# Prologue of a fused two-layer graph network: deeper x buffers, a new order of y products, edge codes and histogram steps, and two gathered blocks instead of one

**Trace summary.** The page is one execution under the profiler, slowest core; times in us unless marked ns, Lnnn a source line. Parts: engine busy times, 40 slices in busy tenths (PEclk is TensorE's granted clock), DMA queues, the critical chain, the costliest instruction groups (busy, mean ns, idle before and its releaser), DMA issues.

```text
span 5445.9 us, 87214 instructions
## 1 busy us (share of the span) xinstructions
PE 4278.3 (79%) x30238; PEld 3646.2 (67%) x30238; DVE 2817.9 (52%) x7211; ACT 2311.8 (42%) x4231; POOL 3059.7 (56%) x3235
## 2 busy tenths in 40 slices
PE   5566878778878888878888778888788787787887
PEld 5555667666667676767676767676666666676766
DVE  4544545555545555555555555555455555455537
ACT  2344444444444444344444444444444444444424
POOL 4544555555556555565555555555555555555551
PEclk8666898989899898989897989898988898898989
DMA  7233444444445454535454545444444445454546
GB/s 212 80 88 91 125 124 127 120 129 119 130 114 144 111 144 110 142 111 142 111 140 118 133 116 133 120 130 124 124 127 121 128 119 133 115 142 115 138 119 154
DMA packets 1004902, 683.89 MB, mean 126 GB/s; under 512 B 805646, under 2 KB 844940, under 8 KB 1004081
## 3 DMA queue, kind: packets, MB, share of 16 engines
q1 hardware_dynamic: 806699, 289.30, 21.9%
q0 software_dynamic: 104896, 219.42, 14.6%
q10 hardware_dynamic: 92870, 169.50, 10.1%
HBM read 497.94 MB, written 179.87 MB: 124 GB/s over the span
## 4 chain that ended last, share of the span: by engine, by line
PE 38%; another core or an unknown queue 28%; ACT 19%; issue 8%; DVE 4%; DVEq 0%; ACTq 0%
ACT stream_a_sb L1015 14%; PE stream_psa L1410 13%; PE stream_psw L1416 7%; PE stream_pse L1401 7%; PE stream_pse L1393 6%; ACT stream_hid L946 4%; PE stream_psw L1453 1%; PE stream_psw L1454 1%; PE stream_psw L1455 1%; DVE stream_col L1128 1%; PE stream_psw L1494 1%; PE stream_pse L1416 0%; ACT L959 0%; DVE ring L1338 0%
## 5 line engine op out<-in xcount | busy, mean ns | idle before, releaser
L916 POOL DMA_INDIRECT ring<-y,ring x2495 | 2378.8, 953 | 1756.0 <-PE stream_pse L1401 872.4
L1015 ACT CAST stream_a_sb<-stream_psa 98x512 fp8e3<-98x512 f32 x3125 | 1736.5, 589 | 2522.0 <-remote 1652.9
L1410 PE MATMUL stream_psa<-stream_col,stream_row 128*98 128x256 f16 x6250 | 1274.9, 308 | 935.0 <-ACT stream_a_sb L1015 637.5
L1410 PEld LDWEIGHTS stream_psa<-stream_col,stream_row 128*98 128x98 f16 x6250 | 743.6, 139 | 1225.9 <-issue 985.6
L1106 DVE TENSOR_TENSOR ring<-stream_pse,ring 128x384 f32<-128x384 f32 x1000 | 487.0, 487 | 1782.6 <-PE stream_pse L1401 989.8
L1416 PE MATMUL stream_psw<-stream_strip,stream_z 128*128 128x256 fp8e3 x9130 | 1347.2, 280 | 25.9 <-issue 19.9
L1401 PE MATMUL stream_pse<-w1b,ring 128*128 128x128 f32 x6250 | 1132.7, 315 | 96.3 <-issue 78.1
L1401 PEld LDWEIGHTS stream_pse<-w1b,ring 128*128 128x128 f32 x6250 | 957.8, 220 | 152.7 <-issue 116.8
L1128 DVE TENSOR_TENSOR stream_col<-stream_psa,stream_twin 128x1536 f16<-128x1536 f16 x1250 | 1016.0, 815 | 0.1
L1416 PEld LDWEIGHTS stream_psw<-stream_strip,stream_z 128*128 128x128 f16 x9130 | 912.6, 100 | 143.6 <-issue 36.0
L1393 PEld LDWEIGHTS stream_pse<-stream_seg,stream_hid 128*128 128x128 f32 x6250 | 861.1, 216 | 10.5 <-issue 4.9
(11 more groups left out here) (209 smaller groups left out, 1648.8 us busy)
## 6 DMA issues: line engine op xcount, KB each, us to landing
A<-stream_a_sb ACTq DMA_DIRECT2D x625, 245.0 KB
stream_strip<-A SPq DMA_DIRECT2D x1862, 80.0 KB
ring<-in_ea_blocks_dram SPq DMA_DIRECT2D x625, 160.0 KB
ring<-y,ring POOLq DMA_INDIRECT x2500
stream_yg<-y,ring POOLq DMA_INDIRECT x625
prologue_xt<-in_xT_dram SPq DMA_DIRECT2D x14, 448.0 KB
y<-prologue_ysb SPq DMA_DIRECT2D x14, 448.0 KB
out_dram<-stream_hid ACTq DMA_DIRECT2D x24, 256.0 KB, 3.5
```

The lines of the kernel that those rows point to most:

```text
L916: nc.gpsimd.indirect_dma_start(out=yg[s.c % YR][:, t, :], out_offset=None, in_=h.y, in_offset=bass.IndirectOffsetOnAxis(ap=idx[s.c // (PH ...
L1015: nc.scalar.copy(a_sb[n % AR][0:RW, j, :], psa[BANK[j]][0:RW, :], saturate=False).then_inc(a_out, 1)
L1410: last = nc.tensor.matmul(psa[BANK[j]][0:RW, e * LOS:(e + 1) * LOS], row1[s.c % 2][:, 2 * j + e, :], col1[s.c % 2][:, 2 * j + e, :], start ...
```

**Starting point.**

| what | value |
|---|---|
| time, median of 3 runs | 4218.32 us (4206.1 to 4218.94) |
| span of the profiled execution | 5445.9 us |
| PE, DVE, ACT, POOL busy in the span | 79%, 52%, 42%, 56% |
| first code turned (PE) | 31.73 us |
| rows of the windows known (DVE, `prologue_at`) | 49.66 us |
| first instruction of the stream on DVE | 154.96 us |

**Task.**

```python
# layer 0: edge network, sum by destination, gated update, residual and norm
msg_in   = concat([x[src], edge_attr_64])            # 400000 edges, x is 12500 x 128
messages = relu(msg_in @ W1.T + b1) @ W2.T + b2
agg      = segment_sum(messages, dst)
x        = layernorm(x + gru_gates(agg, x))          # Wih, bih, Whh, bhh
# layer 1: mean of the neighbours, root term, residual and norm
mean     = segment_sum(x[dst], src) / max(degree(src), 1)
out      = layernorm(x + mean @ weight + x @ root_weight + bias)
```

**Modification.** Six x buffers instead of two, loaded as three pairs of tiles with one transfer each; three y buffers instead of two. Two y products run before the first counting step, four between the turned codes (before codes 0, 1, 4 and 8), and the last eight behind quads 1 to 5. Three of the four counting steps move behind codes 3, 7 and 12, and the steps of the histogram behind all codes. VectorE makes the edge codes ahead of the second one-hot step and the segment keys behind the window rows. The folded weights come behind quad 7. Two blocks of y rows are gathered in the prologue. Window, mask and one-hot buffers share memory now.

```diff
+XB = 6
-Y_EARLY = 4
+Y_EARLY = 6
+YB = 3
+Y_BEFORE = {0: 2, 1: 3, 4: 4, 8: 5}
+Y_AFTER = {1: (6,), 2: (7, 8), 3: (9, 10), 4: (11, 12), 5: (13,)}
+COUNTS = {3: 1, 7: 2, 12: 3}
+FOLD = 7
-AHEAD = 1
+AHEAD = 2
...
-        xt = [m.sb(f"xt{k}", [D, TC]) for k in range(2)]
-        ysb = [m.sb(f"ysb{k}", [P, NT, D]) for k in range(2)]
+        xpair = [m.sb(f"xt{k}", [D, 2 * TC]) for k in range(XB // 2)]
+        xt = [xpair[k // 2][:, k % 2 * TC:(k % 2 + 1) * TC] for k in range(XB)]
+        ysb = [m.sb(f"ysb{k}", [P, NT, D]) for k in range(YB)]
...
-        oh_lo = [m.sb(f"oh_lo{k}", [SR, SQ, P], fp16) for k in range(2)]
+        room = [m.sb(f"room{k}", [P, SQ * P // 2]) for k in range(2)]
+        oh_lo = [room[k][0:SR].bitcast(fp16).rearrange("p (t w) -> p t w", w=P) for k in range(2)]
-        wnd = [m.sb(f"wnd{k}", [P, P, 2]) for k in range(8)]
+        wnd = [room[0][:, k * 2 * P:(k + 1) * 2 * P].rearrange("p (e s) -> p e s", s=2) for k in range(8)]
...
             def load_x(k):
-                if k >= 2:
-                    sp.wait_ge(y_ready, 2 * (k - 1))
-                if k < NC:
-                    sp.dma_start(xt[k % 2][:], h.xT[:, k * TC:(k + 1) * TC]).then_inc(xt_in[k % 2], 16)
+                if k % 2 == 0 and k < NC:
+                    if k >= XB:
+                        sp.wait_ge(y_ready, 2 * (k - XB + 2))
+                    sp.dma_start(xpair[k // 2 % (XB // 2)][:], h.xT[:, k * TC:(k + 2) * TC]).then_inc(xt_in[k // 2 % (XB // 2)], 16)
...
-            load_x(0)
-            sp.wait_ge(src_in, 64)
-            load_x(1)
+            for k in range(XB):
+                load_x(k)
+            for k in range(2):
+                store_y(k)
+            load_x(XB)
             for n in range(EP):
+                if n in Y_BEFORE:
+                    store_y(Y_BEFORE[n])
+                    load_x(Y_BEFORE[n] + XB - 1)
                 store_e(n)
-            for k in range(Y_EARLY):
-                store_y(k)
-                load_x(k + 2)
...
-            y_copy(0)
+            for k in range(2):
+                y_copy(k)
...
             for n in range(EP):
+                if n in Y_BEFORE:
+                    y_copy(Y_BEFORE[n])
                 e_copy(n)
-            for k in range(1, Y_EARLY):
-                y_copy(k)
...
-                if q + Y_EARLY < NC:
-                    y_copy(q + Y_EARLY)
+                for k in Y_AFTER.get(q, ()):
+                    y_copy(k)
...
             sample_digits()
-            for q in range(2):
+            onehots_of(0)
+            edge_codes()
+            for q in range(1, 4):
                 onehots_of(q)
-            edge_codes()
-            for q in range(2, 4):
-                onehots_of(q)
-            segment_keys()
             histogram()
             running_sum()
             first_edges()
             window_rows()
+            segment_keys()
             keys_inside()
             for q in range(QUADS):
                 keys(q)
                 if q == 5:
                     block_places()
-                if q == QUADS - 2:
+                if q == FOLD + 1:
                     folded_weights()
...
-            y(0)
+            for k in range(2):
+                y(k)
             pe.wait_ge(masks, 7)
-            for q in range(2):
-                count(q)
+            count(0)
             pe.wait_ge(c1_ready, 1)
             pe.wait_ge(lo_ready, 1)
             for n in range(EP):
+                if n in Y_BEFORE:
+                    y(Y_BEFORE[n])
                 turn_codes(n)
-                if n == 3:
-                    count(2)
-                if n == 6:
-                    count(3)
-                if n == 7:
-                    halves()
-                if n == 8:
-                    rows_before()
-                if n == 9:
-                    turn_first()
-            for k in range(1, Y_EARLY):
-                y(k)
+                if n in COUNTS:
+                    count(COUNTS[n])
+            halves()
+            rows_before()
+            turn_first()
             pe.wait_ge(e_out, EP)
             for q in range(QUADS):
                 turn_windows(q)
                 if q >= 1:
                     degrees(q - 1)
-                if q + Y_EARLY < NC:
-                    y(q + Y_EARLY)
-                if q == QUADS - 3:
+                for k in Y_AFTER.get(q, ()):
+                    y(k)
+                if q == FOLD:
                     pe.wait_ge(given, 96)
```

More of the change, by code:

```diff
@@ L198, in prologue @@
         iota98 = m.sb("iota98", [P, 4 * P])
-        wnd = [m.sb(f"wnd{k}", [P, P, 2]) for k in range(8)]
+        wnd = [room[0][:, k * 2 * P:(k + 1) * 2 * P].rearrange("p (e s) -> p e s", s=2) for k in range(8)]
         far = lo[:, 0:4 * P]
-        mask = [m.sb(f"mask{k}", [P, 3, 4 * P], fp16) for k in range(2)]
+        mask = [room[1][:, k * 6 * P:(k + 1) * 6 * P].bitcast(fp16).rearrange("p (k n) -> p k n", k=3) for k in range(2)]
         deg2 = h.deg_own
@@ L207, in prologue @@
         base, low = m.sb("base", [1, BLOCKS]), m.sb("low", [1, BLOCKS])
-        rel, clamped = m.sb("rel", [1, BLOCKS]), m.sb("clamped", [1, BLOCKS])
-        fits = m.sb("fits", [1, BLOCKS])
+        rel, fits = room[1][0:1, 12 * P:12 * P + BLOCKS], room[1][0:1, 12 * P + BLOCKS:12 * P + 2 * BLOCKS]
+        clamped = room[0][0:1, 16 * P:16 * P + BLOCKS]
         okays = m.sb("okays", [1, 1])
@@ L218, in prologue @@
         psh, psm = m.ps("psh"), m.ps("psm")
-        xt_in, src_in, dst_in = m.sems("xt_in", 2), m.sem("src_in"), m.sem("dst_in")
+        xt_in, src_in, dst_in = m.sems("xt_in", XB // 2), m.sem("src_in"), m.sem("dst_in")
         samples_in, dst_col_in, w_in, kept_in, given = m.sem("samples_in"), m.sem("dst_col_in"), m.sem("w_in"), m.sem("kept_in"), m.sem("given")
         iotas, masks, w1b_zero = m.sem("iotas"), m.sem("masks"), m.sem("w1b_zero")
-        y_ready, y_out, y_stored = m.sem("y_ready"), m.sem("y_out"), m.sems("y_stored", 2)
+        y_ready, y_out, y_stored = m.sem("y_ready"), m.sem("y_out"), m.sems("y_stored", YB)
         hi_ready, c1_ready, lo_int, lo_ready = m.sem("hi_ready"), m.sem("c1_ready"), m.sem("lo_int"), m.sem("lo_ready")
@@ L251, in load_x @@
             def load_x(k):
-                if k >= 2:
-                    sp.wait_ge(y_ready, 2 * (k - 1))
-                if k < NC:
-                    sp.dma_start(xt[k % 2][:], h.xT[:, k * TC:(k + 1) * TC]).then_inc(xt_in[k % 2], 16)
+                if k % 2 == 0 and k < NC:
+                    if k >= XB:
+                        sp.wait_ge(y_ready, 2 * (k - XB + 2))
+                    sp.dma_start(xpair[k // 2 % (XB // 2)][:], h.xT[:, k * TC:(k + 2) * TC]).then_inc(xt_in[k // 2 % (XB // 2)], 16)
             def store_y(k):
                 sp.wait_ge(y_out, 2 * k + 2)
-                sp.dma_start(h.y_rows[k], ysb[k % 2][:]).then_inc(y_stored[k % 2], 16)
+                sp.dma_start(h.y_rows[k], ysb[k % YB][:]).then_inc(y_stored[k % YB], 16)
             def store_e(n):
@@ L288, in _ @@
                 store_y(k)
-                load_x(k + 2)
+                load_x(k + XB - 1)
             sp.wait_ge(sums, 3)
@@ L294, in _ @@
             sp.wait_ge(kept_in, 16 * (len(h.weights) + 1))
-            sp.wait_ge(y_stored[0], 16 * ((NC + 1) // 2))
-            sp.wait_ge(y_stored[1], 16 * (NC // 2))
+            for k in range(YB):
+                sp.wait_ge(y_stored[k], 16 * len(range(k, NC, YB)))
             sp.wait_ge(moved, 16)
@@ L306, in y_copy @@
             def y_copy(k):
-                if k >= 2:
-                    act.wait_ge(y_stored[k % 2], 16 * (k // 2))
+                if k >= YB:
+                    act.wait_ge(y_stored[k % YB], 16 * (k // YB))
                 for n, (a, b) in enumerate(halves_of):
                     act.wait_ge(y_ready, 2 * k + n + 1)
-                    nc.scalar.copy(ysb[k % 2][:, a:b, :], psy[n][:, 0:(b - a) * D].rearrange("p (j d) -> p j d", d=D)
+                    nc.scalar.copy(ysb[k % YB][:, a:b, :], psy[n][:, 0:(b - a) * D].rearrange("p (j d) -> p j d", d=D)
                                    ).then_inc(y_out, 1)
@@ L403, in _ @@
                 nc.gpsimd.indirect_dma_start(
-                    out=wnd[t % 8][:].rearrange("p e s -> p (e s)"), out_offset=None, in_=h.E_wnd,
+                    out=wnd[t % 8].rearrange("p e s -> p (e s)"), out_offset=None, in_=h.E_wnd,
                     in_offset=bass.IndirectOffsetOnAxis(ap=at[:, t:t + 1], axis=0)).then_inc(wnd_in[t % 8], 16)
-            for k in range(2):
-                pool.wait_ge(y_stored[k], 16 * ((NC + 1 - k) // 2))
+            for k in range(YB):
+                pool.wait_ge(y_stored[k], 16 * len(range(k, NC, YB)))
             pool.wait_ge(h.idx_in[0], 16)
@@ L572, in y @@
             def y(k):
-                pe.wait_ge(xt_in[k % 2], 16 * (k // 2 + 1))
+                pe.wait_ge(xt_in[k // 2 % (XB // 2)], 16 * (k // XB + 1))
                 for n, (a, b) in enumerate(halves_of):
@@ L577, in y @@
```

(2 more changed lines are left out.)

**Predicted.** GpSimd was taken to set the end where the change acts. 18 - 10 - 2 = 6 us off, and 2 more from the stream, gave 4218 - 8 = 4210 us, range 4190 to 4230.

**Effect.** New time over old: 1.0018, so close to no change.

The changed kernel takes 4215.32 us, the median of 22 runs (4208.44 to 4225.28). The kernel before takes 4207.29 us in 22 runs beside it (4198.21 to 4218.94). The ratio is 1.0018, 95% interval 1.0011 to 1.0024: the change costs about 8 us.

A forecast was written before the change was run, and what follows sets the result against it.

The forecast's parts named there:

- the gain, put at 18 us: Window gathers to first y gather: about 15 of 16.6 us of GpSimd's waits for TensorE and 3 us more go.
- the later start of the window gathers, put at 10 us: Code stage: gathers wait for code stores queued on SP behind moved x and y tiles, 7.2 MB; start 10 us later.
- The bound: Prologue's window gathers: GpSimd sets the end where the change acts; gathers and issue gaps need 60.6 us, run 79.9 us.
- Two blocks gathered ahead, put at 2 us of cost: Prologue's end: five more y gathers, 1.25 us each, add 6 us, mostly hidden; 2 us counted in the sum.
- about 4 of the 6 us: Prologue's end: share of the added y gathers hidden by GpSimd's slack behind VectorE's tail and weights folded earlier.
- The 2 us hoped for from the stream: Stream after the prologue: 2 us more off, added to the 6 us.
- The strongest way to the other side: Code stage: code stores, copied through three buffers, queue behind x and y; gathers start 30 us later, time 4230 us.

**Why the prediction was wrong.**

The change was forecast to take 8 us off, to 4210 us. It adds 8 us: 4207.29 us before, 4215.32 us after, ratio 1.0018 (1.0011 to 1.0024). The time lies inside the range that was given, but on the other side of the kernel before. That the number comes within 5.3 us is luck: the 4218 us it was taken from is the median of three runs, 11 us above the 4207.29 us of 22. Two steps of the sum failed: the gain, put at 18 us, measured 5.8 us, and the later start of the window gathers, put at 10 us, measured 15.3 us.

**The main cause.** The changed kernel reads x further ahead and stores y earlier, in the stage in which the edge codes are turned and stored. In that stage the DMA engines are then full, the code stores land late, their ring of three buffers stalls ScalarE, and the window gathers, which need all codes stored, start at 73.39 us instead of 58.10 us. The stretch from 30 to 50 us shows it, in the kernel before (a second trace of it, from an execution of 4202.8 us) and after (the last two columns are DMA share and GB/s):

```profile
30.00:50.00 20.00, 14.54 (x174) 12.29 (x171) 18.67 (x15) 7.06 (x12) 7.77 (x11) 1.00 0.61 152
```

```profile
30.00:50.00 20.00, 12.33 (x135) 11.33 (x133) 15.50 (x5) 7.30 (x12) 3.16 (x4) 0.85 1.00 318
```

The engines are busy for less time than before in all columns but ScalarE's, and the transfers fill the stretch. ScalarE's waits for code stores in the first 80 us show the hold-up (us in total, times, longest), before and after:

```profile
ACT prologue_ek L328 <- DMA E<-prologue_ek: 2.3, 1, 2.3
```

```profile
ACT prologue_ek L338 <- DMA E<-prologue_ek: 16.3, 4, 6.8
```

ScalarE's last code copy comes at 66.70 us instead of 51.05 us, and from there to the first window gather it is 6.7 us, against 7.1 us before: the whole delay is there before the last copy. With only the x tiles 6 to 11 read behind the codes, and all else as changed, the gathers start at 63.06 us, 10.33 of the 15.29 us earlier, and the kernel takes 4206.96 us, ratio 0.9998 (0.9989 to 1.0007): no loss that can be measured is left. Giving half of the code stores a queue of their own, with the same bytes in the stage, leaves it: 4218.19 us, ratio 1.0020 (1.0011 to 1.0029). What the y stores and y products between the codes add was not measured by themselves. With them behind the codes too the gathers start at 59.28 us, and the last wait ahead of them is then for VectorE's window rows, which the change puts behind all codes.

**The bound: right, and wider than said.** The prediction held that GpSimd sets the end where the change acts. It does, and its y gathers then set the pace of the stream. In the second trace of before and in that of after, from the first y gather to the start of the last one, it is 3928.95 and 3931.99 us. So the 9.47 us by which the first y gather comes later (140.22 us against 130.75 us) are not made up.

**The gain of 18 us: wrong, 5.8 us.** The prediction took 16.6 us of GpSimd's waits for TensorE and 3.17 us ahead of the first y gather from one trace whose execution, at 5445.9 us, was 29% longer than the timed 4218 us; that difference stood beside the rows and was not used. In an execution of 4202.8 us these waits are 11.1 and 0.65 us, and with nothing changed but a second block gathered ahead the first is 10.8 us. That x read ahead removes such waits was right: the change leaves 4.1 us of them. But a window gather takes 1007 ns in the mean instead of 964. From the first window gather's start to the last one's it is 5.47 us shorter (65.58 us against 71.05 us), and the pause ahead of the first y gather is 0.35 us shorter: 5.8 us in all.

**The later start, put at 10 us: the right mechanism, too small at 15.3 us.** The prediction counted 7.2 MB of moved tiles and set the idle DMA share against them. The stage did use that share, which rose from 0.61 to 1.00 between 30 and 50 us, but the code chain is not fed by bytes alone: each code copy waits for the store three copies earlier. Such a store (KB of each, median us from issue to landing, first 80 us) took, before and after:

```profile
E<-prologue_ek SPq DMA_DIRECT2D x12, 128.0 KB, 2.1
E<-prologue_ek POOLq DMA_DIRECT2D x12, 128.0 KB, 3.2
```

```profile
E<-prologue_ek SPq DMA_DIRECT2D x12, 128.0 KB, 5.0
E<-prologue_ek POOLq DMA_DIRECT2D x12, 128.0 KB, 5.3
```

The sum of bytes against idle share left out what one small store pays beside the large transfers.

**Two blocks gathered ahead, put at 2 us of cost: no cost.** The kernel before with two blocks ahead takes 4209.52 us, ratio 1.0002 (0.9993 to 1.0011); the change with one block ahead keeps the loss, at 4214.49 us, ratio 1.0015 (1.0006 to 1.0024). The same gathers stand in one chain on GpSimd on either side of the prologue's end. The reason that was given did not hold, though: about 4 of the 6 us were to hide behind VectorE's tail, but the stream's first work comes 20.0 us after the start of the last window gather instead of 13.7 us, so nothing is hidden there. The 2 us hoped for from the stream did not come either: the stretch from the first y gather to the last is 3.0 us longer. The kernel before with two blocks ahead has 3931.48 us there too, so single traces show no gain and no clear cost.

**The sum.** Between the second trace of before and that of after, the first y gather comes 15.3 - 5.5 - 0.3 = 9.5 us later, where 18 - 10 had been forecast to come out 8 us earlier; the medians differ by 8.0 us. The strongest way to the other side named this cause, with a start 30 us later; half of that was enough, since the gain set against it was only a third of the 18 us.

**What to carry to other kernels.**

Before waits are read as a gain, set the span of the profiled execution beside the timed runs; where they differ by a quarter, take another trace or count such waits as an upper bound. Prefetched tiles are not free in a stage that passes small stores through a short ring: look at the DMA share of that stage, and at the time from issue to landing of the small transfers. Here it was enough, to lose the loss, to leave the code stage the first six x tiles and read the next six behind it; none of the kernels measured here is clearly faster than the one before.

**What the runs showed of the hardware that was not expected.**

The code stores of 128 KB on SP's queue took 2.1 us at the median at a DMA share of 0.61, 2.6 us at 0.80 (y products and later x tiles behind the codes), 4.2 us at 0.93 (only the later x tiles behind them) and 5.0 us at 1.00 (the whole change). The order is not a strict one: with one block gathered ahead they took 4.6 us at 1.03. Issued by ScalarE on a queue of their own they took 6.8 us at a share of 1.06: issuing from another engine bought no priority. The shares are those of 30 to 50 us, the medians those of the first 80 us. The x pairs of 896 KB took 15.8 us at the median in the changed kernel.
